# Summing the expert results: gather, add on VectorE and plain scatter in place of the accumulating DMA

### Which function is being tuned?

```python
# x: (8, 512, 256) f32, 4096 tokens of 256
x = x + 0.5 * moe(layernorm(x))
x = x + attn(layernorm(x))        # gelu(x @ keys.T) / l2norm * sqrt(1024) @ values, 1024 keys
x = x + 0.5 * moe(layernorm(x))

def moe(x):                       # E = 8 experts, top K = 2, F = 512, C = 1280 slots per expert
    gates, experts = top_k(softmax(x @ Wg), 2)        # gates renormalised over the kept ones
    inp = slots of each expert, (8, 1280, 256)        # a token fills up to two slots
    a, g = split(inp @ W_in)                          # 256 -> 1024
    out = (gelu(a) * g) @ W_out                       # 512 -> 256
    return for each token, the sum over its slots of gate * out
```

### What does the change do?

The accumulating DMA, ScalarE's scaling and the special last expert go. For every chunk GpSimd now gathers the current sums of its slots' tokens into `io` (one chunk ahead inside an expert, and for an expert's first chunk after all earlier scatters have landed), VectorE adds psum times gate to them, and a plain scatter writes them back. Inside one expert no token has two slots. An expert's first chunk is added two steps later than the others. Empty slots have an index outside the tensor and are skipped by the bounds check. Layer 2's sums tensor is the output itself, so the copy at the end is gone.

```diff
-    sums = [nc.dram_tensor(f"token_sums{n}", (TOKENS + P, D), F32, kind="Internal").ap() for n in range(2)]
     x_flat = x_in.rearrange("b l d -> (b l) d")
-    out_flat = out.rearrange("b l d -> (b l) d")
+    sums = [nc.dram_tensor("token_sums", (TOKENS, D), F32, kind="Internal").ap(), out.rearrange("b l d -> (b l) d")]
...
-                sp.wait_ge(slot_stored[b], 32 * ((last + 1 - b) // 2) + 32)
-            sp.dma_start(out_flat.rearrange("(a r) d -> a (r d)", a=4 * P),
-                         sums[1][0:TOKENS, :].rearrange("(a r) d -> a (r d)", a=4 * P)).then_inc(out_copied, 16)
-            sp.wait_ge(out_copied, 16)
-            sp.wait_ge(out_stored, 16 * SL * CPE)
+                sp.wait_ge(slot_stored[b], 32 * LAYER_CHUNKS + 32)
...
+                def load_sums(i, q):
+
                     for s in range(SL):
                         n = q % CPE * SL + s
                         nc.gpsimd.indirect_dma_start(
-                            out=final_rows(q - CPE)[:, s, :], out_offset=None, in_=sums[1],
-                            in_offset=bass.IndirectOffsetOnAxis(ap=cur_out[:, q // CPE, n:n + 1], axis=0)).then_inc(final_loaded[q - CPE], 16)
-
-                def store_final(q):
-
-                    pool.wait_ge(cur_ready, (NPAIR - 1) * 6 + copies[0])
-                    pool.wait_ge(final_done, q - CPE + 1)
-                    if q == CPE:
-                        pool.wait_ge(out_copied, 16)
-                    pool.sem_inc(pool_step, 1)
+                            out=sum_rows[q % 2][:, s, :], out_offset=None, in_=sums[layer],
+                            in_offset=bass.IndirectOffsetOnAxis(ap=cur_out[:, q // CPE, n:n + 1], axis=0),
+                            bounds_check=TOKENS - 1, oob_is_err=False).then_inc(sum_loaded[q % 2], 16)
+
+                def store_sums(i, q):
+
                     for s in range(SL):
                         n = q % CPE * SL + s
                         nc.gpsimd.indirect_dma_start(
-                            out=out_flat, out_offset=bass.IndirectOffsetOnAxis(ap=cur_out[:, q // CPE, n:n + 1], axis=0),
-                            in_=final_rows(q - CPE)[:, s, :], in_offset=None,
-                            bounds_check=TOKENS - 1, oob_is_err=False).then_inc(out_stored, 16)
-
-                def store_slots(i, q, sl, last):
-
-                    if sl == 0:
-                        pool.wait_ge(cur_ready, i * 6 + copies[0])
-                        pool.wait_ge(result_copied, i * PAIR + (layer * LAYER_CHUNKS + q + 2 + 1))
-                        pool.wait_ge(slot_stored[(q + 1) % 2], i * (32 * PAIR // 2) + 32 * (layer * LAYER_CHUNKS // 2 + (q - 1) // 2 + 2))
-                    else:
-                        pool.wait_ge(slot_stored[q % 2], i * (32 * PAIR // 2) + 32 * (layer * LAYER_CHUNKS // 2 + q // 2 + 1) + 16)
-                    pool.sem_inc(pool_step, 1)
-                    n = q % CPE * SL + sl
-                    nc.gpsimd.indirect_dma_start(
-                        out=sums[layer], out_offset=bass.IndirectOffsetOnAxis(ap=cur_out[:, q // CPE, n:n + 1], axis=0),
-                        in_=slot_out[q % 2][:, sl, :], in_offset=None, compute_op=ALU.add).then_inc(slot_stored[q % 2], 16)
+                            out=sums[layer], out_offset=bass.IndirectOffsetOnAxis(ap=cur_out[:, q // CPE, n:n + 1], axis=0),
+                            in_=sum_rows[q % 2][:, s, :], in_offset=None,
+                            bounds_check=TOKENS - 1, oob_is_err=False).then_inc(slot_stored[q % 2], 16)
+
+                def rows_free(i, q):
+
+                    pool.wait_ge(slot_stored[q % 2], i * (32 * PAIR // 2) + 32 * (layer * LAYER_CHUNKS // 2 + q // 2 + 1))
+
+                def all_stored_before(i, q):
+
+                    rows_free(i, q)
+                    rows_free(i, q + 1)
 
                 def pair(i, last):
                     for q in range(PAIR):
                         b, j = divmod(q, CPE)
-                        final = layer == 1 and last and b == 1
-                        if j == 0:
-                            copy_rows(cur_out, rows_out, b, i * 2 + b)
                         if j == 0 and not (last and b == 1):
                             copy_rows(cur_in, rows_in, 1 - b, i * 2 + (b + 1))
-                        if j == CPE - 1 and not (last and b == 1):
+                        if j == 1 and not (last and b == 1):
+                            copy_rows(cur_out, rows_out, 1 - b, i * 2 + (b + 1))
+                        if j == 2 and not (last and b == 1):
                             copy_mask(1 - b, i * 2 + (b + 1))
-                        if final and j == 0:
-                            before_q = layer * LAYER_CHUNKS + q
-                            for p in range(2):
-                                pool.wait_ge(slot_stored[p], i * (32 * PAIR // 2) + 32 * ((before_q + 1 - p) // 2) + 32)
-                        if final and j < 3:
-                            for n in range(2 * j, min(2 * j + 2, CPE)):
-                                load_final(CPE + n)
-                        if final:
-                            store_final(q)
-                        else:
-                            store_slots(i, q, 0, last)
                         if not (last and q + 4 >= PAIR):
+                            pool.wait_ge(cur_ready, i * 6 + copies[0])
+                            pool.sem_inc(pool_step, 1)
                             load_slots(q + 4)
-                        if not final:
-                            store_slots(i, q, 1, last)
+                        if j == 0:
+                            all_stored_before(i, q)
+                            pool.sem_inc(pool_step, 1)
+                            load_sums(i, q)
+                        if j < CPE - 1:
+                            if j:
+                                rows_free(i, q + 1)
+                                pool.sem_inc(pool_step, 1)
+                            load_sums(i, q + 1)
+                        pool.wait_ge(result_added, i * PAIR + (layer * LAYER_CHUNKS + q + 3))
+                        pool.sem_inc(pool_step, 1)
+                        store_sums(i, q)
...
-            part = TOKENS // 2
-            for n in range(2):
-                pool.dma_start(sums[0][n * part:(n + 1) * part, :].rearrange("(a r) d -> a (r d)", a=2 * P),
-                               x_flat[n * part:(n + 1) * part, :].rearrange("(a r) d -> a (r d)", a=2 * P)).then_inc(slot_stored[n], 16)
-                pool.dma_start(sums[n][TOKENS:TOKENS + P, :], zeros[:, 0:D]).then_inc(slot_stored[n], 16)
+            part = TOKENS // 4
+            for n in range(4):
+                pool.dma_start(sums[0][n * part:(n + 1) * part, :].rearrange("(a r) d -> a (r d)", a=P),
+                               x_flat[n * part:(n + 1) * part, :].rearrange("(a r) d -> a (r d)", a=P)).then_inc(slot_stored[n % 2], 16)
...
-                        if layer == 1 and last and q >= CPE + 2:
-                            pe.wait_ge(final_done, q - CPE - 1)
-                        else:
-                            pe.wait_ge(result_copied, i * PAIR + (layer * LAYER_CHUNKS + q + 1))
+                        pe.wait_ge(result_added, i * PAIR + (layer * LAYER_CHUNKS + q + 1))
...
-                def back(i, s, last=False):
-                    q, ft = divmod(s, FT)
-                    if ft == FT - 1 and not (layer == 1 and last and q >= CPE):
-                        chunk = i * PAIR + (layer * LAYER_CHUNKS + q)
-                        act_e.wait_ge(second_done, i * STEPS + (layer * LAYER_STEPS + s + 1))
-
-                        act_e.wait_ge(slot_stored[q % 2], i * (32 * PAIR // 2) + 32 * (layer * LAYER_CHUNKS // 2 + q // 2 + 1))
-                        act_e.wait_ge(gate_picked, chunk + 1)
-                        for sl in range(SL):
-                            ins = nc.scalar.activation(slot_out[q % 2][:, sl, :], bank[4 + q % 2][:, sl * D:(sl + 1) * D],
-                                                       ACT.Identity, scale=slot_gate[:, q % 2, sl:sl + 1])
-                        ins.then_inc(result_copied, 1)
...
+                def add_result(i, q):
+
+                    dve.wait_ge(second_done, i * STEPS + (layer * LAYER_STEPS + (q + 1) * FT))
+                    dve.wait_ge(sum_loaded[q % 2], i * (32 * PAIR // 2) + 32 * (layer * LAYER_CHUNKS // 2 + q // 2 + 1))
+                    dve.wait_ge(gate_picked, i * PAIR + (layer * LAYER_CHUNKS + q + 1))
                     for sl in range(SL):
                         ins = nc.vector.scalar_tensor_tensor(
-                            final_rows(q - CPE)[:, sl, :], bank[4 + q % 2][:, sl * D:(sl + 1) * D], slot_gate[:, q % 2, sl:sl + 1],
-                            final_rows(q - CPE)[:, sl, :], ALU.mult, ALU.add)
-                    ins.then_inc(final_done, 1)
+                            sum_rows[q % 2][:, sl, :], bank[4 + q % 2][:, sl * D:(sl + 1) * D], slot_gate[:, q % 2, sl:sl + 1],
```

(89 more changed lines are left out.)

### What did one profiled run look like?

One profiled execution on the slowest core, in us unless ns is written; L12 is line 12 of the kernel. 1 busy time (PEld: TensorE's weight loads), 2 busy tenths in 40 slices (PEclk: granted clock), 3 DMA queues, 4 the chain that ended last, 5 costly groups with the idle time before them and its releaser, 6 DMA issues. The chain is left out here.

```text
span 1217.1 us, 22151 instructions
## 1 busy us (share of the span) xinstructions
PE 1034.8 (85%) x7922; PEld 994.8 (82%) x7922; DVE 741.1 (61%) x2232; ACT 477.0 (39%) x994; POOL 621.7 (51%) x579
## 2 busy tenths in 40 slices
PE   4655998999999999269999997479999999898936
PEld 3644998999899999258999996279999999898936
DVE  4987765666567565135566656766666656565624
ACT  4532433333334332147777775233333334233201
POOL 3446555655556555325444443565554555555543
PEclk9956999999899999769999999579999999999969
DMA  9603344344343433250111111045354343443461
GB/s 333 191 22 89 46 101 105 62 105 105 56 107 66 92 59 51 30 190 18 36 36 53 36 36 53 18 101 111 54 102 102 56 104 61 94 104 53 57 187 33
DMA packets 75894, 100.90 MB, mean 83 GB/s; under 512 B 16042, under 2 KB 65962, under 8 KB 75680
## 3 DMA queue, kind: packets, MB, share of 16 engines
q0 software_dynamic: 30944, 47.09, 22.5%
q1 hardware_dynamic: 44864, 52.64, 13.3%
HBM read 66.51 MB, written 42.40 MB: 89 GB/s over the span
## 5 line engine op out<-in xcount | busy, mean ns | idle before, releaser
L612 PE MATMUL bank<-xT,w_hl 128*128 128x256 f32 x3840 | 525.3, 287 | 5.3 <-DVE xT L1076 2.8
L612 PEld LDWEIGHTS bank<-xT,w_hl 128*128 128x128 f32 x3840 | 488.7, 194 | 6.5 <-DVE xT L1076 3.6
L431 POOL DMA_INDIRECT token_sums<-io,cur_out x150 | 244.7, 1631 | 290.0 <-DMA token_sums<-io,cur_out 211.6
L817 ACT ACTIVATE act<-bank 128x256 f32<-128x256 f32 x320 | 122.9, 384 | 523.0 <-PE bank L612 523.0
L628 PE MATMUL bank<-w_hl,m_ring 128*128 128x256 f32 x1920 | 284.7, 285 | 23.0 <-DVE m_ring L1112 20.8
L1108 DVE TENSOR_TENSOR act<-act,bank 128x256 f32<-128x256 f32 x320 | 134.7, 421 | 239.5 <-ACT act L817 239.3
L628 PEld LDWEIGHTS bank<-w_hl,m_ring 128*128 128x128 f32 x1920 | 255.2, 193 | 24.1 <-DVE m_ring L1112 21.4
L385 POOL DMA_INDIRECT rows<-normed_tokens,cur_in x160 | 164.1, 1026 | 49.0 <-issue 48.2
L1112 DVE TENSOR_TENSOR m_ring<-act,m_ring 128x256 fp32r<-128x256 f32 x320 | 136.6, 427 | 10.9
L524 POOL TENSOR_TENSOR sqsum<-sqsum,sq 128x512 f32<-128x512 f32 x56 | 72.6, 1297 | 91.9 <-ACT sq L904 91.8
L1110 DVE CAST m_ring<-act 128x256 fp32r<-128x256 f32 x320 | 100.4, 314 | 11.0
(11 more groups left out here) (133 smaller groups left out, 950.4 us busy)
## 6 DMA issues: line engine op xcount, KB each, us to landing
w_raw<-in_L_ffn_W_in SPq DMA_DIRECT2D x16, 1024.0 KB
normed_tokens<-xn SPq DMA_DIRECT2D x16, 516.0 KB, 3.8
w_raw<-in_L_ffn_W_out SPq DMA_DIRECT2D x16, 512.0 KB
x<-in_L_attn_inputs SPq DMA_DIRECT2D x8, 512.0 KB, 7.9
x<-token_sums SPq DMA_DIRECT2D x8, 512.0 KB, 7.4
token_sums<-x SPq DMA_DIRECT2D x8, 512.0 KB, 2.9
rows<-normed_tokens,cur_in POOLq DMA_INDIRECT x160
token_sums<-io,cur_out POOLq DMA_INDIRECT x150, 3.8
```

The source lines that it names most:

```text
L431: nc.gpsimd.indirect_dma_start(out=sums[layer], out_offset=bass.IndirectOffsetOnAxis(ap=cur_out[:, q // CPE, n:n + 1], axis=0), in_=slot_o ...
L612: mm = nc.tensor.matmul(bank[s % 4][:, half * SW:(half + 1) * SW], w_in_hl[:, (q // CPE) % 2, a, kt, f0:f0 + P], xT[:, q % 2, c, kt, 0:SW] ...
L817: nc.scalar.activation(m_act[:, s % 4, :], bank[s % 4][:, 0:SW], ACT.Gelu).then_inc(gelu_done, 1)
```

### What were the times without the change?

| what | value |
|---|---|
| time, median of 3 runs | 1224.74 us (1219.16 to 1226.47) |
| the profiled execution | 1218.88 us |
| its span in the trace | 1217.1 us |
| PE / DVE / ACT / POOL busy | 85% / 61% / 39% / 51% |
| PE waiting for the gathered token rows (L594) | 32.8 us in 25 waits |
| POOL, mean gap before a row gather (L385) | 48.2 us over 160, 0.30 us each |
| the accumulating DMA, issue to landing, median | 3.8 us |
| the reload of x after the first expert layer (L279), first issue | at 516.5 us |
| PE waiting before its second product (L628), longest wait, in the last expert | 20.0 us |
| a plain gather of sums and plain scatter in the last expert, to landing | 2.9 us, 2.4 us |

### What was expected?

The prediction took GpSimd, slowed by serialised accumulating DMAs, to bound the expert layers slightly over TensorE, and TensorE afterwards. Savings of 20 + 13 + 19 = 52 us took 1224.7 to 1173 us, range 1153 to 1193.

### What happened to the run time?

Faster: a run takes 5.4% less time than it did.

The changed kernel takes 1158.99 us (median of 4 runs, 1157.6 to 1162.47) against 1225.61 us before (4 runs, 1219.16 to 1227.62): a ratio of 0.9461, 95% interval 0.9419 to 0.9503, 66.6 us less. The two profiled executions span 1217.1 and 1155.8 us, 61.3 apart; the one of before was the shortest of its runs, 6.7 us under the median, the one of after 1.4 under its own. That is the other 5.3 us.

A forecast was written before the change was run, and what follows sets the result against it.

The forecast's parts named there:

- GpSimd sets the pace before, TensorE after: Expert layers: GpSimd's 9.39 us a chunk falls to 8.5, under TensorE's 9.0, so the pace becomes TensorE's.
- pace term: Expert layers: 0.3 us saved on each of 75 chunks, about 20 us.
- The end of the first expert layer: Lagging GpSimd stores before x is reloaded: about 7 us needed instead of 20, saving 13 us.
- The stall ahead of the last expert: TensorE's 20 us standstill behind drained stores, output copy and competing gathers goes, except 1 or 2 us: 19 us saved.
- VectorE has room for two adds a chunk: Expert layers: VectorE gains two adds, some 0.45 us per chunk, but is 70% busy and has room.
- The other side: GpSimd bounds at 10 us per chunk: 80 chunks lose 50 us, about 1242 us; slower by over 1%: chance 0.02.
- the ends: Savings at the first expert layer's end, 13 us, and ahead of the last expert, 19 us.
- The sum: Whole kernel: 20 + 13 + 19 = 52 us saved, from 1224.7 to 1173 us.

The follow-up runs named there:

- the kernel with two tensors: Kernel before, with every second tile accumulated into a DRAM tensor of its own that nothing reads, without the wait inside a chunk: 1165.24 us, ratio 0.948.

### Why was the prediction right, and where its terms were off?

The main cause of the 66.6 us is the wait of one accumulating DMA for the landing of the one before it. With that wait taken out of every chunk of the old kernel, it took 1165.24 us against 1226.59, 61.4 us less. There every second tile was accumulated, right behind the first, into a tensor that nothing reads, which leaves its adds out of the result; the accumulating DMAs, ScalarE's scaling and the output copy were kept. The wait cost time in the three ways that the prediction named: GpSimd's pace, its lag at the end of the first layer, and TensorE's stall ahead of the last expert, to which the output copy added.

- **GpSimd sets the pace before, TensorE after.** Right in the main. Before, GpSimd stood 211.6 us before its accumulating DMAs for landings, and its cycle in the second layer was 9.9 us a chunk. After, its six plain DMAs take 1.0 us and a gap of 0.30 each. I forecast a cycle of 8.5; the trace has 7.85 between the row gathers of two successive chunks with no real wait and no index copy between them (1044.43 to 1052.28), and 9.23 with an index copy (989.12 to 998.35). Over six experts it is 9.3, which includes waits: in the second layer GpSimd stood 23.8 us for scatters to land and 12.6 us for VectorE's adds. TensorE took 9.24 us a chunk there, and needs 9.06 when nothing holds it (316.00 us for 2652 instructions, 76 a chunk, all of them busy, in the old kernel without the wait). So GpSimd and TensorE run nearly even after the change too.
- **The size of the pace term.** Forecast 20 us; measured 25.9, 9.3 in the first expert layer and 16.6 in the second. The step that was mis-sized took one interval of 9.39 us between two chunks' first accumulating DMAs for the whole cycle. That is a usual interval, but not the mean: the 34 intervals of the second layer average 9.91 us, raised above all by the five that coincide with a load of the next expert's weights and take 11.0 to 13.3. From 915.69 us on they are 9.44, 9.15, 12.78, 9.11 and 9.31. A second error took some of that back: TensorE was to run at 9.0 us a chunk afterwards and took 9.24, about 9 us on 37 chunks of the second layer. The gains of the layers are near to what TensorE had waited for token rows in each before, 9.4 and 16.7 us; why the first waited less was not separated.
- **The end of the first expert layer.** Forecast 13 us, measured 15.0: from TensorE's last product to the reload of x 20.3 us before and 5.3 after. With only the wait inside a chunk gone the reload comes as early, at 492.8 against 492.2 us.
- **The stall ahead of the last expert.** Forecast 19, measured 20.0. That the copy to the output causes part of it was right, and the mechanism has two sides. With the copy held back until two gathers had landed, the link of the chain that waits for the gathered sums fell from 13.72 to 2.76 us and the first stall from 20.0 to 8.6, but TensorE then waited 12.9 us for token rows whose gathers stood behind the first scatter, and that behind the copy; the kernel took 1232.14 us against 1226.59. The changed kernel, without the copy, has neither. With the copy alone put back into it, at its end, it took 1173.47 us, 14.5 more.
- **VectorE has room for two adds a chunk.** Mostly right: they take 0.476 us each, and VectorE's busy share rises from 61% to 69%. But 38.6 us of its waits are for the gathered sums to land, mostly near an expert's start, and TensorE takes 10.7 us of waits for hidden tiles over the whole kernel, 4.9 of them in the second layer. The kernel with only the wait inside a chunk gone had none of these in the second layer up to the last expert.
- **The other side.** With GpSimd as the bound at 10 us a chunk the time was to be 1242 us. It did not come to that, at 9.3 us a chunk. (The sum has 33 us won at the ends where its terms, 13 and 19, make 32.)
- **The sum.** 52 us forecast, 61.3 between the profiled executions, 66.6 between medians. 5.9 us of the shortfall are the pace term, 2.0 and 1.0 the ends, 0.4 the stretch from the reload of x to the second layer, and 5.3 us is that I counted from the profile of an execution 6.7 us under the median of before.

So the change is one large gain and a small one. Against the kernel with only the wait inside a chunk gone, the gathers and adds bring 6.2 us more by the medians (1165.24 to 1158.99). The two were timed in different rounds, and the intervals of their ratios to before overlap (0.9459 to 0.95, and 0.9419 to 0.9503), so the size of that gain is not settled. The 12.4 us stall of the last expert goes, and about half of that seems to be given back, which fits TensorE's new waits and was not separated further.

One rival design stands untried, and the timing speaks for it. Inside an expert no token has two slots, so the wait whose removal gave the 61.4 us always stood between two tiles that share no token. Accumulating DMAs into one tensor, with one wait for all landings between experts, would keep every add. Whether that gives the right sums, and in what time, no run here shows. The Trainium skill, page "DMA: Bandwidth & Descriptors", section "Two DMAs through the same engine are not ordered", says that the completion semaphore is the order a kernel has; no run here tests what happens without it. The changed kernel keeps to it where rows may meet: its plain scatters need no wait inside an expert, and the wait for all landings falls once per expert.

### What carries over to other kernels?

Look at what the issuing engine waits for between its DMAs: a busy share of 51% hid an engine that set the pace, since it stood 211.6 us for landings, about 3 us each time. Ask then whether the rows on both sides of such a wait can meet at all. With the wait gone the kernel was faster even with 480 indirect DMAs in place of 330. Take the cycle over a whole outer period, here an expert of five chunks with its load of weights, and not between two neighbours. And when a wait is shortened, ask what else stands in order behind the same engine.

### What did the runs show of the hardware that I had not expected?

- Issuing an accumulating indirect DMA of 128 rows of 1 KB occupied GpSimd 1.6 us, a plain one 1.0 us in either direction. From issue to landing the first took 3.8 us (median, before) and a plain scatter 2.4 us. A plain gather of 128 token rows, each 8 bytes longer, took 3.7 us in the kernel after, so being plain does not by itself make a landing short. The Trainium skill, page "DMA: Bandwidth & Descriptors", section "Anatomy of one DMA — SWDGE (gpsimd) path", gives a fixed cost of about 2.0 us per DMA of GpSimd, mostly the receipt of the write. The 2.4 us of the plain scatters are near that, the 3.7 us of the row gathers are not.
- While the 4 MB copy ran and the core's DMA traffic was 331 GB/s (1160 to 1170 us before), the chain waited 13.72 us for the gather of a chunk's sums, and 14.75 us in the kernel with two tensors; with the copy held back it waited 2.76 us.
- Loads of weights seem to lengthen landings too. In the kernel before, with 1.5 MB of weights issued at 886.1 us and traffic of 197 GB/s, the accumulating DMA issued at 887.38 held the next one back until 895.43, 8.05 us, where 4.6 to 4.8 is usual. Five of the six loads of the second layer coincide with GpSimd's long cycles. No run took the loads away.
- Short waits can cost more than their length. In the changed kernel with a wait for the landing put between a chunk's two scatters (1295.74 us), TensorE waited 89.9 us in 38 pieces, none over 4.9 us, and its busy time for the same matmuls grew by another 46.5 us, at a granted clock of 0.91 to 0.97 in the windows of the expert layers, where 1.00 is 2.4 GHz and 0.5 the lower level of 1.2 GHz. My estimate of 30 to 60 us for that kernel, where 137 were measured, had counted only the waits, and at 10 us a chunk where 11.1 were measured.
